# Two queues for the first rows, an unsplit first half, and a later transpose of block 1

**Profiler page.** How to read it: one execution, slowest core, us unless ns; L and a number is a source line. 1 busy time by engine, 2 the same in 40 slices (tenths; PEclk the granted TensorE clock), 3 DMA queues, 4 the chain that set the end, 5 groups by cost and what they waited for, 6 DMA issues and landing times.

```text
span 1602.3 us, 15424 instructions
## 1 busy us (share of the span) xinstructions
PE 1472.6 (92%) x4564; PEld 841.5 (53%) x4564; DVE 1430.1 (89%) x1096; ACT 487.8 (30%) x515; POOL 1013.9 (63%) x642
## 2 busy tenths in 40 slices
PE   0168999999999999999999999999999999999999
PEld 0034555565555555565555655555555655556555
DVE  0157999989999899999999899998999899998995
ACT  0012333333333333233333323333333332323232
POOL 7778888888888778686868868686786830000000
PEclk9979999999999999999999999999999999999999
DMA  3576878967777767676786777767766666785520
GB/s 96 111 174 158 191 173 193 219 157 171 171 170 165 186 169 167 164 169 154 173 188 171 165 169 161 179 163 174 178 162 171 154 169 160 177 201 133 118 59 0
DMA packets 113401, 255.68 MB, mean 160 GB/s; under 512 B 23862, under 2 KB 54303, under 8 KB 113346
## 3 DMA queue, kind: packets, MB, share of 16 engines
q1 hardware_dynamic: 92912, 249.68, 63.1%
q0 software_dynamic: 20416, 5.43, 4.0%
q10 hardware_dynamic: 18, 0.01, 0.0%
HBM read 236.40 MB, written 18.62 MB: 159 GB/s over the span
## 4 chain that ended last, share of the span: by engine, by line
PE 67%; DVE 18%; issue 8%; POOL 2%; DMA 2%; SPq 1%; ACT 0%; DVEq 0%; POOLq 0%; ACTq 0%
PE acc L759 39%; DVE prod L551 9%; PE acc L769 9%; PE acc L765 8%; PE acc L766 8%; DVE low L562 6%; POOL emb L370 2%; PE ps_m L793 2%; DMA shift_x<-x_dram 1%; DVE cur L608 1%; SPq L246 1%; PE ps_m L783 1%; PE ps_m L785 1%; DVE cur L613 1%; PE ps_m L800 0%
## 5 line engine op out<-in xcount | busy, mean ns | idle before, releaser
L370 POOL DMA_INDIRECT emb<-in_tbl,ids_now x624 | 1005.5, 1611 | 282.2 <-issue 187.1
L759 PE MATMUL acc<-prod,w_sb 128*128 128x512 f32 (+1 forms) x2048 | 939.5, 596 | 30.3 <-DVE prod L545 15.5
L551 DVE TENSOR_TENSOR prod<-tile_x,tile_h 128x1280 f32<-128x1280 f32 x512 | 737.3, 1483 | 59.5 <-PE acc L769 34.4
L485 ACT ACTIVATE high<-prod 128x1024 fp32r<-128x1024 f32 (+2 forms) x320 | 365.8, 1143 | 963.7 <-PE acc L769 679.7
L759 PEld LDWEIGHTS acc<-prod,w_sb 128*128 128x128 f32 (+1 forms) x2048 | 387.8, 191 | 399.5 <-issue 358.7
L562 DVE TENSOR_TENSOR low<-prod,high 128x1024 fp32r<-128x1024 f32 (+2 forms) x320 | 423.3, 1323 | 1.5 <-ACT high L485 1.5
L765 PE MATMUL acc<-high,w_high 128*128 128x512 f32 (+1 forms) x704 | 407.1, 578 | 0.0
L545 DVE TENSOR_TENSOR prod<-shift_x 117x2048 f32<-117x2048 f32 (+1 forms) x128 | 258.1, 2017 | 90.5 <-DMA shift_x<-x_dram 63.3
L766 PE MATMUL acc<-high,w_low 128*128 128x512 f32 (+1 forms) x704 | 277.5, 394 | 0.0
L769 PE MATMUL acc<-low,w_high 128*128 128x512 f32 (+1 forms) x704 | 223.5, 406 | 43.5 <-DVE low L562 42.8
L765 PEld LDWEIGHTS acc<-high,w_high 128*128 128x128 f32 (+1 forms) x704 | 133.5, 190 | 94.6 <-issue 73.1
(11 more groups left out here) (49 smaller groups left out, 188.7 us busy)
## 6 DMA issues: line engine op xcount, KB each, us to landing
tile_x<-x_dram SPq DMA_DIRECT2D x160, 512.0 KB, 8.5
shift_x<-x_dram SPq DMA_DIRECT2D x465, 156.0 KB
tile_h<-h_dram SPq DMA_DIRECT2D x128, 512.0 KB, 11.0
emb<-in_tbl,ids_now POOLq DMA_INDIRECT x624, 2.3
h_dram<-next_h SPq DMA_DIRECT2D x32, 256.0 KB, 5.6
x_dram<-emb_t SPq DMA_DIRECT2D x30, 256.0 KB, 2.5
shift_x<-x_dram SPq DMA_DIRECT2D x30, 78.0 KB
x_dram<-emb_t SPq DMA_DIRECT2D x32, 56.0 KB, 2.2
```

Source lines behind the costliest of these rows:

```text
L370: nc.gpsimd.indirect_dma_start(out=emb[:, p, f * DIM:(f + 1) * DIM], out_offset=None, in_=tables[f], in_offset=bass.IndirectOffsetOnAxis(a ...
L485: nc.scalar.activation(high[0:rows, part, 0:slab.split, :], prod[0:rows, slot, tiles, :], ACT.Copy).then_inc(high_made, 1)
L551: last = nc.vector.tensor_tensor(prod[:, slot, :, piece:piece + PIECE], tiles[:, :, cols], h[:, u:u + 1, cols].broadcast_to([PART, XT, PIE ...
L759: last = nc.tensor.matmul(acc, w, prod[0:rows, slot, c, :], start=slab.first and c == 0, stop=slab.last and not slab.split and c == many - 1)
```

**Starting point.**

- Time, median of 3 runs: 1610.68 us (1605.29 to 1610.71)
- The profiled execution: 1604.09 us, span 1602.3 us
- PE busy: 1472.6 us (92%)
- DVE busy: 1430.1 us (89%)
- POOL busy: 1013.9 us (63%)
- ACT busy: 487.8 us (30%)

**Reference program.**

```python
e  = jnp.stack([tbl_f[ids[:, f]] for f in range(39)], axis=1)      # (B, 39, 16)
z0 = jnp.einsum('bid,bjd->bdij', x0, x0).reshape(B, D, F0 * F0)     # x0 = e
cur0 = jax.nn.relu(jnp.einsum('bdk,kl->bld', z0, W0))               # L = 128
next_h, direct0 = jnp.split(cur0, 2, axis=1)
z1 = jnp.einsum('bid,bjd->bdij', x0, next_h).reshape(B, D, F0 * Fk)
cur1 = jax.nn.relu(jnp.einsum('bdk,kl->bld', z1, W1))
z  = jnp.sum(jnp.concatenate([direct0, cur1], axis=1), axis=-1)
h = jnp.maximum(jnp.concatenate([z, dense_ctx], axis=1) @ W_top1 + b_top1, 0.0)
y = jnp.maximum(h @ W_top2 + b_top2, 0.0) @ W_top3
```

**Modification.** The shifted rows of the first half are issued by two engines: tiles 0 to 2 by SyncE, tiles 3 and 4 by ScalarE. The prologue's slabs have no split pairs, so they need no rounding and no subtraction. Block 1's transpose on TensorE stands behind slab 11 of FIRST instead of slab 9, and its evacuation on ScalarE behind slab 13 instead of slab 11.

```diff
-PROLOGUE = phase(0, 0)
+
+PROLOGUE = [slab._replace(split=0) for slab in phase(0, 0)]
...
+FIRST_SP = 3
...
-FIRST_STEPS = Steps(relu0_odd=9, evacuate_1=11, halve_direct=13, move_dsum=17, join_direct=20, relu1=12, relu0_even=21,
+FIRST_STEPS = Steps(relu0_odd=9, evacuate_1=13, halve_direct=13, move_dsum=17, join_direct=20, relu1=12, relu0_even=21,
                     transpose=25, evacuate=27, own_shift_1=4, l1_even_end=12, next_0=16, next_0_end=20, next_1=24)
...
+            def load_first_shift(bank):
+
+                for t, shifts in enumerate(SHIFTS[:FIRST_SP]):
+                    for q, a in enumerate(shifts):
+                        src = bass.AP(x_dram.tensor, a * BLOCK_COLS + bank * BANK, [[BLOCK_COLS, FIELDS], [1, BANK]])
+                        sp.dma_start(shift_x[q * FIELDS:(q + 1) * FIELDS, t, bank * BANK:(bank + 1) * BANK],
+                                     src).then_inc(first_shift[bank], 16)
...
             for bank in range(2):
-                load_shift(0, 0, bank * BANK, BANK, first_shift[bank])
+                load_first_shift(bank)
...
             evacuate_first()
-            for i, slab in enumerate(PROLOGUE):
-                if slab.split:
-                    round_high(PROLOGUE, i, 0, 0)
+            act.wait_ge(x_stored, FIRST_XST)
+            for bank in range(2):
+                for t, shifts in enumerate(SHIFTS[FIRST_SP:], FIRST_SP):
+                    for q, a in enumerate(shifts):
+                        src = bass.AP(x_dram.tensor, a * BLOCK_COLS + bank * BANK, [[BLOCK_COLS, FIELDS], [1, BANK]])
+                        act.dma_start(shift_x[q * FIELDS:(q + 1) * FIELDS, t, bank * BANK:(bank + 1) * BANK],
+                                      src).then_inc(first_shift[bank], 16)
...
                 multiply(slab, i, 0, shift_x)
-                if i >= LAG:
-                    subtract_behind(PROLOGUE, i, 0)
-            for i in range(len(PROLOGUE), len(PROLOGUE) + LAG):
-                subtract_behind(PROLOGUE, i, 0)
...
-                    if i == 9 and first:
+                    if i == 11 and first:
                         transpose(1, 1)
```

More of the change, by code:

```diff
@@ L239, in _, with load_shift @@
         def _(sp):
-            def load_shift(x_at, p, at=0, cols=COLS, signal=shift_loaded):
-                base = x_at + p * COLS + at
+            def load_shift(x_at, p):
+                base = x_at + p * COLS
                 for t, shifts in enumerate(SHIFTS):
@@ L244, in load_shift @@
                         src = bass.AP(x_dram.tensor, base + a * BLOCK_COLS,
-                                      [[BLOCK_COLS, FIELDS], [1, cols]])
-                        sp.dma_start(shift_x[q * FIELDS:(q + 1) * FIELDS, t, at:at + cols],
-                                     src).then_inc(signal, 16)
+                                      [[BLOCK_COLS, FIELDS], [1, COLS]])
+                        sp.dma_start(shift_x[q * FIELDS:(q + 1) * FIELDS, t, :],
+                                     src).then_inc(shift_loaded, 16)
+            def load_first_shift(bank):
[4 more added lines that the diff above has]
+                                     src).then_inc(first_shift[bank], 16)
             def load_x(x_at, p):
```

**Outcome.** Change in run time: +0.55%.

The changed kernel is slower: 1616.61 us (median of 6 runs, 1615.19 to 1618.25) against 1608.45 us (median of 6, 1604.13 to 1610.71). The ratio is 1.0055, with a 95% interval of 1.0043 to 1.0068, so between 7 and 11 us were added. The two profiled executions are further apart, 1614.7 against 1602.3 us of span, since the profiled one of before lies at the fast end of its runs. So the traces tell where the time went; the ratio tells how much it is.

The account below looks back on a forecast made before the run. No engine saturated where the change acts; after about 180 us TensorE and VectorE nearly full, so delays reach the end. After about 7 us gained, a product 6 to 9 us late, less 2.6 hidden, gives 1614 us, range 1606 to 1621.

Parts of the forecast that it names:

- The likeliest outcome named: Whole kernel: time the same, within 0.5% of before; chance 0.66.
- the way to slower: Slower by over 0.5%: prologue gains only 4 us, transfers not speeding up, with a 15 us load: about 1620 us; chance 0.21.
- The late chain: Block 1's transpose, evacuation, stores and shift load come later; VectorE's product at 173.5 to 176.5 us, 6 to 9 us late.
- The gain of the start: Prologue: two queues and unsplit products end it near 83 us instead of 90.36, gaining about 7 us.
- the second bank: First half's loads: with two queues, the second bank comes some 2 us earlier than 76.34 us.
- TensorE's own work: Prologue: the second bank's seven products cost 14 matmuls, 6.4 us, after a VectorE product of 2.29 us.
- What TensorE was to hide: At block 1's first product, TensorE runs some 2.6 us behind and hides that much of the delay.
- A net of 3 to 6 us: Delay remaining after block 1's late product, less what TensorE hides: 3 to 6 us, carried to the end.

**Why the prediction was right or wrong.**

The main cause of the longer time is the later place of block 1's transpose and evacuation. With both put back in the changed kernel it took 1601.48 us, a ratio of 0.9973 to the kernel before; with them in the late places, 1.0055. Put back one at a time they bring nothing: the ratio was 1.0055 with only the transpose put back and 1.0055 with only the evacuation put back. Moved alone, in the kernel before, they cost 1.2% (1.0118). The link is the shift load of block 1. It was issued at 166.14 us instead of 152.68, and VectorE waited 15.75 us for it at slab 16, the first that needs it, where it had not waited before.

The time was forecast at 1614 us, within the range of 1606 to 1621, and came as 1616.61. The likeliest outcome named was a difference of at most 0.5%; the ratio of 1.0055 (1.0043 to 1.0068) lies on the edge of that, more likely beyond it. That the time came within 2.6 us of the forecast is in part luck: 1614 was 3.3 us above 1610.68, the median of the first three runs of the kernel before, whose six runs came to 1608.45. The rise was 8.2 us and not 3.3. What happened is closest to the way to slower that the forecast had named, a start that gains only 4 us together with a load of 15 us; the chance given to slower was 0.21. Step by step:

- **The late chain** was right, in mechanism and size. On the clock of the kernel before, the load was expected at 168.4 us: behind the relu of cur, one more rounding, the evacuation and four stores. Slab 12 came 2.3 us earlier after the change (148.56 us instead of 150.90), and 166.14 plus 2.3 is 168.5. From the load's first issue to the product it took 15.2 us, where at most 15.1 had been read from the trace of before. The lower end of the range forecast for the product, 173.5 us, takes 12.1 us for this load; in the five profiles in which VectorE waited for it, it took 14.7 to 16.7 us. The evacuation came 17.1 us later because it now stands behind the rounding of slab 12 and the relu of cur, ahead of which ScalarE was idle for 11.21 and 4.80 us; TensorE ended both waits.

- **The gain of the start** was mis-sized: about 7 us were expected and 2.6 measured (ScalarE's first relu at 87.76 us instead of 90.36); at slab 12 it was 2.3. Two terms failed: TensorE was to end the first half near 83.0 us and ended it at 87.7, of which 3.0 us are the second bank and 1.7 TensorE's own work. The second bank was to come 2 us earlier through the second queue, and came 1.0 us later (77.38 us instead of 76.34). With the two queues alone in the kernel before, the second bank came at 78.13 us and the time was the same (0.9988, 0.9974 to 1.0001). Issuing was thus not the limit, and the busy share of the DMA engines hardly changed: from 57 to 70 us it was 0.81 before and 0.85 after (0.81 with the two queues alone). The forecast had itself said that the transfers fill this time, and had still counted on 2 us. The Trainium skill, page "DMA: Bandwidth & Descriptors", section "Issuing engines are not separate DMA queues", says that transfers started by different engines run on the same 16 DMA engines and that several issuers save only the time to issue; the trace agrees, with issuing done 1.7 us earlier (11.37 us instead of 13.04) and the bank no earlier.

- The second failed term of that gain is **TensorE's own work**. The sum let the second bank's seven products begin when that bank came, as though the first seven were done. In the changed kernel the first bank came at 70.24 us and TensorE then worked through both banks in one piece of 15.05 us: the first matmuls were 0.85 us apart, the later ones 0.43. So the end hung on the first bank as well. Why the first ones were slower is not shown; their pace is that of the stretch at half clock further on, but the granted clock reads 1.00 here, from 72.6 to 87.8 us.

- **The gain itself is real.** Unsplit products alone made the kernel faster (0.9984, 0.9974 to 0.9994), and unsplit products with the two queues, at the old places of transpose and evacuation, gave 0.9973 (0.9961 to 0.9984), some 2.6 and 4.3 us of 1605. The part of the second queue in this is not shown.

- **What TensorE was to hide**, about 2.6 us because it ran behind VectorE, did not stay hidden. It began slab 14's low part at 184.78 us instead of 173.80, 11.0 us late where VectorE was 13.5 us late (181.30 against 167.81), so about 2.5 us were hidden at first. But TensorE had then been idle for 12.60 us, and the granted clock was 0.52 of full from 185.8 to 191.2 us, so for nearly all of that stretch it ran at the lower of its two levels, 1.2 GHz instead of 2.4. Slab 15's six matmuls took 5.30 us instead of 2.73; from slab 14's low part to slab 16 it took 7.5 us instead of 4.4, and slab 16 began 14.1 us late (192.31 us instead of 178.22). The sum had put these 3.1 us at nothing. From there on both engines carry 14.1 us to the last block.

A net of 3 to 6 us had been forecast; in the profiled pair it was 12.4 us, and the timed runs put it at 7 to 11 us. The forecast erred by what the start did not give (4.7 us), by taking a load as short as 12.1 us for its lower end, and by what the slower stretch of TensorE took back (3.1 us), not in the direction of the chain.

**What to carry to other kernels.**

A step that feeds a round trip through DRAM should not be moved back without counting that trip: here 15 us lay between the first load and the product, and next to no slack was left before the change (with the two queues alone, VectorE already waited 0.67 us at that place). Whether a place earlier than that of the kernel before gains anything was not tried. When engines run in order, look behind which wait the step really ends up: the evacuation was moved by two slabs and came 17 us later, because the two steps that then stood ahead of it wait for TensorE, for 11.21 and 4.80 us, and TensorE had waited for VectorE, which stands still for about 8 us ahead of slab 12 in either kernel. With the store issued in that halt, the rows were there when VectorE wanted them; with the store behind it, VectorE waited 15.75 us. If two engines hand a step on, putting one of them back is no test of the other; put both back.

A faster start moved all that hangs on it, the late load too, but by 2.3 us only, where the new place in the list cost the evacuation 17 us. Time such parts one by one.

**What the runs showed that was not expected.**

The first bank was multiplied later with two queues than with one in every profile taken: between 68.03 and 70.24 us (five profiles) against 66.68 to 67.75 us (three). That is not only a later start of issuing: from the first issue it took 11.05 to 13.53 us against 10.09 to 10.88 us. For the second bank the two overlap, 76.62 to 78.13 us against 74.09 to 76.75 us. The timed runs show no cost of it, so that it is told as seen and not as explained.

The wait of VectorE cost TensorE twice: once in idle time (12.60 us), and once in the pace that it came back with. The second part was about 3.1 us (7.5 us from slab 14's low part to slab 16, against 4.4 before), and the granted clock read 0.52 in that stretch.
